# Routed experts of a vision tower: one pass over 128-row blocks becomes two passes over 64-row blocks

**Profile.** How to read it: one execution, slowest core, us unless ns; L and a number is a source line. 1 busy time by engine, 2 the same in 40 slices (tenths; PEclk the granted TensorE clock), 3 DMA queues, 4 the chain that set the end, 5 groups by cost and what they waited for, 6 DMA issues and landing times.

```text
span 266.4 us, 4445 instructions
## 1 busy us (share of the span) xinstructions
PE 183.7 (69%) x1402; PEld 129.0 (48%) x1402; DVE 133.1 (50%) x470; ACT 83.4 (31%) x229; POOL 106.8 (40%) x169
## 2 busy tenths in 40 slices
PE   0998999979887699988973069999997555131000
PEld 0233565645555476666652059998995332111000
DVE  2527457856777766564457804465554221000076
ACT  2011755555555334455412024544441110000000
POOL 3014422277544544445555501323200777777000
PEclk9999999997999755555555558999999997555555
DMA  7997999999974442200000185884325112112013
GB/s 263 347 372 216 314 421 422 415 373 356 307 195 91 98 94 80 48 22 20 20 14 21 49 250 168 262 249 131 109 69 171 43 50 56 52 49 58 15 60 99
DMA packets 29214, 42.96 MB, mean 161 GB/s; under 512 B 2753, under 2 KB 21377, under 8 KB 27905
## 3 DMA queue, kind: packets, MB, share of 16 engines
q1 hardware_dynamic: 26176, 35.27, 40.5%
q0 software_dynamic: 3008, 7.34, 9.1%
HBM read 24.45 MB, written 18.15 MB: 160 GB/s over the span
## 4 chain that ended last, share of the span: by engine, by line
PE 51%; issue 14%; DVE 13%; DMA 7%; another core or an unknown queue 6%; ACT 3%; SPq 2%; POOL 2%; DVEq 0%; POOLq 0%; ACTq 0%
PE scores L481 9%; PE bank L580 6%; PE bank L416 6%; DMA X<-xp 5%; PE scores L470 4%; PE bank L589 4%; PE bank L456 3%; PE scores L589 3%; DVE h L998 3%; DVE go L831 2%; PE bank L572 2%; PE bank L448 2%; PE bank L504 2%; PE scores L572 2%
## 5 line engine op out<-in xcount | busy, mean ns | idle before, releaser
L1085 POOL DMA_INDIRECT X<-expert_rows,slots x32 | 30.3, 948 | 23.1 <-DMA expert_rows<-ys 13.6
L1057 POOL DMA_INDIRECT expert_rows<-xrow,slots x32 | 32.4, 1011 | 14.2 <-issue 8.3
L416 PE MATMUL bank<-X,W 128*128 128x512 f32 x48 | 27.8, 682 | 6.9 <-DVE W L770 6.3
L481 PEld LDWEIGHTS scores<-vg,ST 64*64 64x64 f32 x512 | 21.7, 172 | 10.6 <-issue 10.6
L682 ACT ACTIVATE qm<-bank,bqm,C 128x128 f32<-128x128 f32 x64 | 24.1, 458 | 7.9 <-PE bank L449 7.9
L964 DVE TENSOR_TENSOR hT<-bank,gs 64x512 f32<-64x512 f32 x17 | 11.8, 695 | 25.0 <-ACT gs L739 25.0
L1042 POOL TENSOR_TENSOR VE<-MV,EPS 128x3 f32<-128x3 f32 x20 | 4.0, 198 | 49.4 <-issue 26.7
L481 PE MATMUL scores<-vg,ST 64*64 64x16 f32 x512 | 23.2, 233 | 0.3 <-DVE ST L878 0.2
L831 DVE TENSOR_TENSOR go<-scores,vg 64x128 f32<-64x128 f32 x32 | 9.2, 288 | 26.6 <-PE scores L481 24.7
L1073 POOL DMA_DIRECT2D expert_rows<-ys x12 | 9.1, 760 | 32.9 <-DVE ys L977 32.9
L470 PE MATMUL scores<-qm,kT 64*64 64x256 f32 x128 | 13.9, 511 | 8.8 <-DVE go L831 8.5
(11 more groups left out here) (132 smaller groups left out, 397.6 us busy)
## 6 DMA issues: line engine op xcount, KB each, us to landing
expert_rows<-EW SPq DMA_DIRECT2D x10, 1024.0 KB, 15.2
X<-xp SPq DMA_DIRECT2D x12, 512.0 KB, 7.0
xb<-expert_rows SPq DMA_DIRECT2D x16, 256.0 KB, 3.5
expert_rows<-ys POOLq DMA_DIRECT2D x12, 256.0 KB, 3.2
EW<-w SPq DMA_DIRECT2D x4, 512.0 KB
EW<-wp SPq DMA_DIRECT2D x3, 640.0 KB, 6.5
XE<-xe SPq DMA_DIRECT2D x4, 384.0 KB, 13.0
expert_rows<-ys SPq DMA_DIRECT2D x4, 256.0 KB, 2.6
```

What stands on the lines that cost most here:

```text
L416: mm = nc.tensor.matmul(CONV[:, :], w, x, start=(j == 0), stop=(j == NCH + 1))
L481: mm = nc.tensor.matmul(S[toks, c, AVC + hh * HD:AVC + (hh + 1) * HD], ST[toks, t % 2, hh], vg[toks, t % 4, hh * HD:(hh + 1) * HD], start= ...
L1057: pool.indirect_dma_start(buf, bass.IndirectOffsetOnAxis(ap=slots[:, k, t:t + 1], axis=0), xrow[:, t % XR], None).then_inc(sent[t % XR], 16)
L1085: pool.indirect_dma_start(pr[:, t, k], None, buf, bass.IndirectOffsetOnAxis(ap=slots[:, k, t:t + 1], axis=0)).then_inc(pr_in[t // TS], 16)
```

**Timings so far.**

- time, median of 3 runs: 268.18 us (267.74 to 268.31)
- time of the profiled execution, its span: 268.31 us, 266.4 us
- granted TensorE clock, mean: 0.778 of full
- TensorE busy, weight loads: 183.7 us (69%), 129.0 us (48%)
- VectorE, ScalarE, GpSimd busy: 133.1, 83.4, 106.8 us
- last send to the table issued: 150.43 us
- first and last matmul of the experts: 155.72 us, 202.83 us
- first and last gather issued: 207.08 us, 245.92 us
- last addition ends, last store issued: 264.2 us, 264.6 us

**Reference program.**

```python
h = h + _L0_attn_ref(_layernorm(h), ...)
xf = _layernorm(h).reshape(-1, d)                      # 2048 x 128
scores = jax.nn.sigmoid(xf @ gate_w.T)                 # 64 experts
top_scores, top_idx = jax.lax.top_k(scores, 2)
top_scores = top_scores / (top_scores.sum(-1, keepdims=True) + 1e-20) * 2.5
flat_e = top_idx.reshape(-1)
oh = jax.nn.one_hot(flat_e, 64)
pos = jnp.take_along_axis(jnp.cumsum(oh, axis=0), flat_e[:, None], axis=1)[:, 0] - 1
buf = jnp.zeros((64, 256, d)).at[flat_e, pos].set(jnp.repeat(xf, 2, axis=0), mode='drop')
hh = jax.nn.silu(einsum('ecd,edh->ech', buf, w1)) * einsum('ecd,edh->ech', buf, w3)   # 64 hidden
y = jnp.einsum('ech,ehd->ecd', hh, w2)
y_pairs = jnp.where((pos < 256)[:, None], y[flat_e, jnp.minimum(pos, 255)], 0.0)
routed = (y_pairs.reshape(-1, 2, d) * top_scores[..., None]).sum(axis=1)
shared = jax.nn.silu(xf @ sw1) * (xf @ sw3) @ sw2
out = h + shared + routed
```

**Patch.** The experts run twice, over 64-row blocks. The first pass takes the rows of tiles 0 to 8, the second those of tiles 9 to 15, which go to a second part of the table. A unit is now eight experts; each pass has eight units and one for its overflow (up to eight blocks of 64 rows). The first pass's units are placed in the head's steps: one in step 15, one in step 16, two in each step from 17 to 20, and the rest behind the head. Two experts share the 128 partitions: 64 rows of one above 64 of the other in loads and transposes, and the two halves of the partitions in down. The results leave PSUM on ScalarE (one expert of a pair) and VectorE (the other). All result stores are on the sync engine's queue. The gathers of tiles 0 to 8 wait for the first pass's stores alone, those of tiles 9 to 15 for the second's. Tiles 9 to 15 need two running counts, one over their own part and one over all (for the limit of 256); the shared expert follows the second pass. The core of the diff:

```diff
...
+TA = 9
+SB = 64
+PE_EX = 2
+EG = 8
+EP = EG // PE_EX
 NEG = NE // EG
-NOV = 32
+NGP = NEG + 1
+NJ = CAP // SB - 1
+NOV = 40
+NX = NOV // EG - 1
 NWL = 4
 WEX = NE // NWL
+NW2 = 2
...
+        def early_units(i):
+
+            first = 0 if i == NT - 1 else 1 if i == NT else 2 + 2 * (i - NT - 1)
+            return (first, None) if i <= NT else (first, first + 1)
...
+            def load_a(q):
+
+                if last_at(q) >= 0:
+                    sp.wait_ge(xbT_ps, last_at(q) + 1)
+                for a in range(PE_EX):
+                    sp.dma_start(xb[a * SB:(a + 1) * SB, place_of(q)], a_rows(q, a)).then_inc(xb_in[place_of(q)], 16)
...
+            def load_over(q, half, n):
+
+                if q > OVA:
+                    last = last_at(q)
+                    sp.wait_ge(xbT_ps, last + 1)
+                    sp.wait_ge(gu_ps, last + 1)
+                    sp.wait_ge(ey_ps, last + 1)
...
                 for e in range(EG):
-                    row = sp.value_load(ovrow[0:1, bass.ds(n * EG + e, 1)], min_val=0,
-                                        max_val=NE * CAP + (NOV - 1) * BLK)
-                    sp.dma_start(buf[bass.ds(row, BLK), :], ys[:, z, e]).then_inc(put_over, 16)
+                    a, at = e % PE_EX, n * EG + e
+                    row = sp.value_load(ovrow[0:1, half, bass.ds(at, 1)], min_val=0, max_val=SLOTS - SB)
+                    sp.dma_start(xb[a * SB:(a + 1) * SB, NW, e // PE_EX], buf[bass.ds(row, SB), :]
+                                 ).then_inc(xb_in[NW], 16)
+                    exp = sp.value_load(ovexp[0:1, half, bass.ds(at, 1)], min_val=0, max_val=NE - 1)
+                    sp.dma_start(w13o[:, e], w13[bass.ds(exp, 1)].rearrange("e d n -> (e d) n")).then_inc(ow_in, 16)
+                    sp.dma_start(w2o[a * HID:(a + 1) * HID, e // PE_EX],
+                                 w2[bass.ds(exp, 1)].rearrange("e d n -> (e d) n")).then_inc(ow_in, 16)
...
+            sp.wait_ge(filled, 16 * FILLS)
+            sp.wait_ge(bmain_filled, 16 * BFILLS)
+            sp.wait_ge(spare_filled, 16)
             for n in range(XR):
-                sp.wait_ge(sent[n], 16 * TOPK * (NT // XR))
+                sp.wait_ge(sent[n], 16 * TOPK * len(range(n, TA, XR)))
             for q in range(NW):
-                load_rows(q)
+                load_a(q)
             sp.wait_ge(list_ready, 1)
-            for g in range(NW, NEG):
-                if (g - NW) % 2 == 0 and (g - NW) // 2 < EG:
-                    load_overflow(0, (g - NW) // 2)
-                load_rows(g)
-            store_overflow(0, OVER)
-            for q in range(OVER + 1, NB):
-                sp.wait_ge(ys_ready, q + 1)
-                sp.dma_start(first_blocks(group(q)), ys[:, q % NY]).then_inc(put_late, 16)
-            more = sp.value_load(ovn[0:1, 0:1], min_val=0, max_val=NOV // EG - 1)
-            for n in range(MORE):
+            load_over(OVA, 0, 0)
+            for q in range(NW, NEG):
+                load_a(q)
+            for q in range(NEG):
+                store_a(q)
+            for n in range(XR):
+                sp.wait_ge(sent[n], 16 * TOPK * len(range(n, NT, XR)))
+            for q in range(B0, B0 + NW):
+                load_b(q)
+            store_over(OVA, 0, 0)
+            sp.wait_ge(list_ready, 2)
+            load_over(OVB, 1, 0)
+            for q in range(B0 + NW, OVB):
+                load_b(q)
+            for q in range(B0, OVB):
+                store_b(q)
+            store_over(OVB, 1, 0)
...
+                    pe.wait_ge(xbT_ready, NQ)
...
+            def turn_rows(q):
+
+                pe.wait_ge(xb_in[place_of(q)], loaded(q))
+                if q == 0:
+                    pe.wait_ge(yT_ready, NG)
+                elif q == B0 + 1:
+                    pe.wait_ge(th_ready, NT)
+                else:
+                    pe.wait_ge(xbT_ready, q if single(q) else q - 1)
+                for p in range(EP):
+                    mm = nc.tensor.transpose(tr_bank(q)[:, p * P:(p + 1) * P], xb[:, place_of(q), p], ident)
+                mm.then_inc(xbT_ps, 1)
+
+            def gate_up(q):
+                if is_over(q):
+                    pe.wait_ge(ow_in, 32 * EG * over_uses(q))
+                else:
+                    pe.wait_ge(w13_in[(q % NGP) * EG // WEX], 16)
+                if q == 0:
+                    pe.wait_ge(h_ready, NT)
+                elif q == B0 + 1:
+                    pe.wait_ge(av_read, NT)
+                else:
+                    pe.wait_ge(hT_ready, q if single(q) else q - 1)
+                pe.wait_ge(xbT_ready, q + 1)
+                for e in range(EG):
+                    p, a = e // PE_EX, e % PE_EX
+                    w = w13o[:, e] if is_over(q) else W13[:, q % NGP * EG + e]
+                    at = (a * EP + p) * SB
+                    mm = nc.tensor.matmul(gu_bank(q)[:, at:at + SB], w, xbT[:, q % 2, p, a * SB:(a + 1) * SB],
+                                          start=True, stop=True)
+                mm.then_inc(gu_ps, 1)
+
+            def down(q):
+                if not is_over(q):
+                    pe.wait_ge(w2_in[(q % NGP) * NW2 // NEG], 16)
+                if q < 2:
+                    pe.wait_ge(qk_ready, NT)
+                    pe.wait_ge(g_ready, NT)
+                else:
+                    pe.wait_ge(ye_ready, q - 1)
+                    pe.wait_ge(yo_ready, q - 1)
+                pe.wait_ge(hT_ready, q + 1)
+                for p in range(EP):
+                    for a in range(PE_EX):
+                        half = slice(a * HID, (a + 1) * HID)
+                        w = w2o[half, p] if is_over(q) else W2[half, q % NGP * EP + p]
+                        mm = nc.tensor.matmul(y_bank(q, a)[half, p * P:(p + 1) * P], hT[half, q % 2, p], w,
+                                              start=True, stop=True)
+                mm.then_inc(ey_ps, 1)
+
+            def unit(q0, k):
+
+                if k < NGP:
+                    turn_rows(q0 + k)
+                if 0 <= k - 1 < NGP:
+                    gate_up(q0 + k - 1)
+                if 0 <= k - 2 < NGP:
+                    down(q0 + k - 2)
...
+                if i > SOONEST:
+                    unit(0, early_units(i)[0])
...
+                if i == SOONEST:
+                    unit(0, 0)
+                if i > NT:
+                    unit(0, early_units(i)[1])
...
+            for k in range(DONE, UNITS):
+                unit(0, k)
+            for k in range(UNITS):
+                unit(B0, k)
...
+            def evac_rows(q):
+                act.wait_ge(xbT_ps, q + 1)
+                if q >= 2:
+                    act.wait_ge(gu_ps, q - 1)
+                nc.scalar.activation(xbT[:, q % 2].rearrange("p e s -> p (e s)"), tr_bank(q)[:, :], ACT.Copy
+                                     ).then_inc(xbT_ready, 1)
+
+            def gate(q):
+
+                act.wait_ge(gu_ps, q + 1)
+                if q >= 2:
+                    act.wait_ge(hT_ready, q - 1)
+                nc.scalar.activation(gs[HID:P, q % 2], gu_bank(q)[0:HID, :], ACT.Silu).then_inc(gs_ready, 1)
+
+            def evac_even(q):
+                act.wait_ge(ey_ps, q + 1)
+                if q >= NY:
+                    act.wait_ge(put[q % NY], stored_to(q - NY))
+                nc.scalar.activation(ys[0:HID, q % NY].rearrange("p e n -> p (e n)"), y_bank(q, 0)[0:HID, :], ACT.Copy
+                                     ).then_inc(ye_ready, 1)
+
+            def unit(q0, k):
+
+                if k < NGP:
+                    evac_rows(q0 + k)
+                if 0 <= k - 1 < NGP:
+                    gate(q0 + k - 1)
+                if 0 <= k - 2 < NGP:
+                    evac_even(q0 + k - 2)
...
+            def hidden(q):
+                dve.wait_ge(gs_ready, q + 1)
+                if q >= 2:
+                    dve.wait_ge(ey_ps, q - 1)
+                n = EP * SB
+                nc.vector.tensor_tensor(hT[0:HID, q % 2].rearrange("p e s -> p (e s)"), gu_bank(q)[HID:P, 0:n],
+                                        gs[HID:P, q % 2, 0:n], ALU.mult)
+                nc.vector.tensor_tensor(hT[HID:P, q % 2].rearrange("p e s -> p (e s)"), gu_bank(q)[HID:P, n:2 * n],
+                                        gs[HID:P, q % 2, n:2 * n], ALU.mult).then_inc(hT_ready, 1)
+
+            def evac_odd(q):
+                dve.wait_ge(ey_ps, q + 1)
+                if q >= NY:
+                    dve.wait_ge(put[q % NY], stored_to(q - NY))
+                nc.vector.tensor_copy(ys[HID:P, q % NY].rearrange("p e n -> p (e n)"), y_bank(q, 1)[HID:P, :]
+                                      ).then_inc(yo_ready, 1)
+
+            def unit(q0, k):
+
+                if 0 <= k - 1 < NGP:
+                    hidden(q0 + k - 1)
+                if 0 <= k - 2 < NGP:
+                    evac_odd(q0 + k - 2)
...
+            list_b()
+            for k in range(DONE, UNITS):
+                unit(0, k)
+            pair_weights()
+            for k in range(UNITS):
```

(215 more changed lines are left out.)

353 lines of the change are left out of this document (183 added, 170 removed).

**Outcome.** New time over old: 1.183, so slower.

The changed kernel takes 320.54 us (median of 12 runs, 314.53 to 325.28) where the kernel before takes 268.1 us (12 runs). The ratio is 1.183 (95% interval 1.177 to 1.189), so the change makes it slower by 18%; 258 us was forecast.

The account below looks back on a forecast made before the run. Head bound by hand-offs, experts by TensorE. Head to 178 us, stores and loads 5.7, second pass 34, shared rounds 27, additions 9.5, last store 2: about 256 us span, 258 us time, 8 in 10 between 245 and 274.

Parts of the forecast that it names:

- the second pass: Behind the head: nine units with the pipeline's fill take 34 us; the pass replaces 47 us of experts.
- Gathers beside the second pass: The gathers, 40 us in one run before, lie beside the other work and add nothing to the sum.
- fall behind: In the kernel before, shared rounds of 3.36 us fall behind the gathers, so the final additions start only at 254.70 us.
- The overflow chain: Second pass, slower case: 24 small overflow loads hold back last groups and stores; with low clock about 276 us; slower 0.26.
- The clock: A unit of eight experts takes 3.5 us at full clock, up to 6 us at half.
- The head's idle time: Head after 132 us: eight units cost 28 us at full clock, less about 9 us of idle TensorE.
- a head at half clock: Head's end: near 193 us at half clock, near 170 us at full; 178 us was taken.
- The tail: Behind the head: 5.7 us of stores and first loads; later eight shared rounds 27 us, additions 9.5 us, last store 2 us.

**Why the prediction was wrong.**

The forecast was 258 us, the measurement 320.5 us. The main cause is the second pass: it was put at 34 us and took 80.4 us. Half of these 80.4 us is two costs that the forecast took for nothing or named only as a risk; with both taken away, in a kernel that leaves the six real overflow blocks out of the result, the pass took 40.0 us and the kernel 281.5 us, 39 us less.

- **Gathers beside the second pass were counted as free; they were not.** The forecast let the gathers lie beside other work and added nothing for them. While the first 18 gathers run, issued every 1.25 us, TensorE and the sync engine start their instructions late, TensorE after 0.4 to 2.4 us of idle time each: in 17.9 us it works for 2.9 us. With the gathers held until the pass was over, this stretch vanished and the pass took 56.5 us. With the overflow loads made cheap, letting each gather wait for the one before took the kernel from 300.7 to 281.5 us. The profile of before showed the same thing: the shared rounds beside 32 gathers went from 3.36 us to waits of 8.96 us with no engine as the cause, and TensorE's own rows there say "issue":

```profile
228.39 1.23 PE L520 MATMUL bank<-SQ,shT 128*128 128x128 f32 x4 [3.34 <-issue]
...
243.10 1.23 PE L520 MATMUL bank<-SQ,shT 128*128 128x128 f32 x4 [6.69 <-issue]
```

  The forecast read that as rounds that "fall behind" and did not ask what starved them. That was the step that failed. Why the starts are late stays open.
- **The overflow chain was named as the way to a slower kernel and left out of the sum.** The 24 small loads of one pass, with two register loads for every three of them, keep the sync queue for 24 us undisturbed (3 us an expert) and for 40 us beside the gathers; the pass's last row loads and all its stores wait behind them. Ahead of them, the first pass's eight overflow stores take another 9 us of the queue. With three loads and one store in their place (and the real overflow blocks left out) the kernel took 300.7 us, 20 us less. Only four of the first pass's eight slots and two of the second's hold real blocks.
- **The clock made both dearer.** After each of these gaps TensorE comes back at 1.2 GHz: a unit then takes 6.2 us against 3.34 us at 2.4 GHz (the forecast had 6 and 3.5). The granted clock over the changed kernel's second pass was 0.54. With both costs taken away it was 0.52 in the first 20 us of the pass and 1.00 in the last 20, and three units at the low clock cost 9 us more than at the high one, against the 6 us by which the pass still missed its 34. The clock does not always rise that soon: the last 26.1 us of the changed kernel's pass ran without a gap at 0.50.
- **The head's idle time was read rightly, its length was not.** The forecast let the units lengthen the head by 28 us (their own time less 9 us of idle TensorE, between a full and a half clock) and added nothing else. With the first pass moved behind the head the kernel was 9 us slower, so units in the head do gain. That it is 9 us again is partly chance: the pass costs 24 us inside the head and 40 us behind it, and the second pass took 7 us less in the trace of that run. But the head ended at 193.5 us instead of 178, because with no unit in it at all it was already 19 us longer than before (169.2 us against 150.4), and that was not in the sum. What makes up the 19 us is only known in part: VectorE spends 4.3 us on the list of the first pass's overflow between two tiles (140.8 to 145.1 us), and the first send is 7.7 us later in the changed kernel than before, which a smaller region for dropped rows moved by only 2 us. The forecast's figure for a head at half clock, 193 us (its own terms give 190), is met by luck: the clock was 0.73, 0.59 and 1.00 in three stretches between 150 and 195 us.
- **The tail was right.** From the last send to the second pass's first transpose it took 5.9 us (5.7 forecast), the eight shared rounds 26.6 us (27), the additions 9.49 us (9.5).

What stays with both costs taken away is 14 us over before: the head is then 39 us longer (last send at 189.4 us instead of 150.4) and everything behind it only 25 us shorter. Part of the 39 us is the head's growth without any unit; the rest is more expert work. Gate-and-up takes 1.90 us for eight experts with 64 rows against 0.89 us for four with 128, so half the rows cost the same. Down does get cheaper, 1.09 us for eight experts against 1.16 us for four, and so do the transposes, but every expert is done twice: a unit of eight takes 3.34 us in each of two passes where two groups of four took 5.13 us once. The Trainium skill (TensorE: Matmul & The Clock Gate, LDWEIGHTS) says that a weight load costs by the columns of what is loaded. The trace agrees: gate-and-up loads 128 columns of weights before and after and costs 0.11 and 0.12 us an instruction, while down loads the block's own rows as columns, 128 before and 64 after, and its instruction fell from 0.145 to 0.068 us.

**What to carry to other kernels.**

Halving a block's rows saves nothing in a matmul that loads its weights anew for each block (gate-and-up here); a second pass over the same experts then has to pay for it in full, and idle time of TensorE ahead of it (here 9 us) has to be worth that. Before putting gathers beside compute, look in the trace for engines that wait on nothing while gathers run, and try them further apart: with each gather waiting for the one before, they went out every 3.0 us instead of 1.25 us, and the kernel was 19 us faster by the medians, 15 us by the fastest runs. A queue that loads its addresses into registers for every small transfer is a chain of its own (3 us for three transfers here), and whatever stands behind it on the queue waits too; whether the register loads or the number of transfers cost more was not separated.

**What the runs showed of the hardware.**

Beside indirect gathers issued every 1.25 us, instructions of other engines started late, from 8 to 16 us after the first gather until 2 to 4 us after the last one's packets were done: single matmuls started 0.7 to 2.9 us apart, and 16 of them took 14.6 us where the 16 before them had taken 3.5 us. Beside gathers of the same size that each waited for the one before, 3.0 us apart, nothing started late. What carries the delay is not in the trace; the profile names no releaser, and the gathers' packets do not pile up. The Trainium skill (Runtime: NRT & Kernel Launch, Instruction fetch mechanics) says that each sequencer fetches its instructions ahead through a DMA queue of its own and that this is mostly hidden. A fetch held up behind the gathers would be one guess, but the packets in the trace do not bear it out: with the overflow loads in three transfers, no instruction packet moved between 212.8 and 240.3 us, while TensorE's late starts lie between 213.5 and 228.1 us, so what started late had been loaded before.
